# A delta-rule attention and expert layer: square sums in halves, statistics and ranking moved, inverse turned ahead of an expert pair

## The chip, the cores and the metric

The kernel runs on one core of a Trainium2 chip. The metric is device time in microseconds (us), the median of several executions; lower is better.

## The reference

Input is 4 batches of 512 tokens with 256 channels, in float32. One layer computes:

```
q, k, v = silu(conv4(x @ Wq)), silu(conv4(x @ Wk)), silu(conv4(x @ Wv))   # 8 heads of 32
q, k = l2norm(q), l2norm(k);  beta = sigmoid(x @ Wb)
step:  u = beta * (v - k S);  S = S + k u^T;  o = q S          # delta rule over 512 tokens
o = o * rsqrt(mean(o * o) + 1e-5) * norm_w                     # per head
x = layernorm(x + o @ Wo)
probs = softmax(x @ Wr); top 2 of 8, weights divided by their sum
x = layernorm(x + sum_e weight_e * ((silu(x @ Wg_e) * (x @ Wu_e)) @ Wd_e))
```

## The kernel before

The recurrence is cut into 16 chunks of 32 tokens; each of the 32 pairs of head group and chunk has a 32x32 triangular system per head, inverted on VectorE by doubling blocks (2, 4, 8, 16). While attention of batch b is computed, the experts of batch b-1 run in 32 numbered steps (4 token tiles of 8 experts) spread between the parts; batch 0 has no experts beside it, and the experts of batch 3 run alone at the end. An expert step is three float32 products on TensorE for each half of the channels, two activations on ScalarE, and for each second step a multiplication on VectorE. Within the last inversion level (`invert_large`) VectorE calls `step()` to do some of these multiplications; the table `AT_STAGE` says how many steps each call takes. When the inverse is complete, VectorE turns it (line 1044, tile `flipped`), and TensorE, which does expert steps 2 to 15 first, then begins the solve. At the end of a batch the output is normalised, projected, added to x and normalised again; the router's logits then give the expert weights `cw`, which the first experts' activations wait for.

Of the kernel before, what the change touches and what calls it, by code (L numbers as in the profile page):

```python
# [29 lines left out]
ALU = mybir.AluOpType  # L30
# [22 lines left out]
HELD = 8  # L53


DVE_PREPARE, DVE_INVERT, DVE_MIX, DVE_OUT = 10, 42, 63, 16
V_ADDS = HG * (TAPS - 1)


# [5 lines left out]
def blocks(ap):  # L65
    return ap.rearrange("p (g i) -> p g i", i=C)
# [7 lines left out]
def build(nc, x, wq, wk, wv, wb, cq, ck, cv, norm_w, wo, wr, wg, wu, wd, out):  # L74
# [9 lines left out]
    with ctx:  # L84
# [110 lines left out]
        def due(table, n):  # L195
# [18 lines left out]
            sq_done rs_done kn_done Rk_done Rv_done qn_done knf_done rhs1_done mm1_done pt_done A_done  # L214
            high_done TT_done mm2_done wu_done mm4_done m_done n_done
            mm3_done qe_done pu_done mt_done qet_done s_done rec_done o_ready
            otok_done sqo_done on_done of_done wo_ready x1_done pm_done down_done x2_done
            x2T_ready x2T_hi_done x2T_lo_done lg_ready lm_done exp_done cw_done
            gu_ready gated h_done hT_ready hT_done y1_done out_ok
            setup roots_done dve_0 dve_p dve_i dve_a dve_y pool_a stats_done""".split()  # L220
# [1 line left out]

        AT_STAGE = [2, 2, 2, 2, 2, 1, 1, 2]
        SOLVE = 16
        NORM = 32

# [6 lines left out]
        def after_recurrence(prepares):  # L235
            return SOLVE + 8 if prepares else SOLVE + 10
# [4 lines left out]
        def Y3(k, size):  # L241
            return Y[:, k * size * size:(k + 1) * size * size].rearrange("p (i j) -> p i j", j=size)

        def cube(buffer, at, rows, columns, depth):
            return buffer[:, at:at + rows * columns * depth].rearrange("p (i c j) -> p i c j", c=columns, j=depth)
# [23 lines left out]
        def steps(step, first, last):  # L269
            if step:  # L270
                for n in range(first, last):
                    step(n)
# [279 lines left out]
        def _(act):  # L552
# [72 lines left out]
                        between(4 + r // 2)  # L625
                between(6)

            def normalise_o(b):
                act.wait_ge(s["otok_done"], HG * (b + 1))
                act.activation(sqo, otok, ACT.Square).then_inc(s["sqo_done"], 1)  # L630

            def x2_split(b):
                if b is not FIRST:
# [40 lines left out]
            def body(b, prepares, step):  # L674
                if prepares:
                    x_split(b + 1)
                steps(step, EARLY, SOLVE)
                if step is None:
                    high_parts(1)
                    high_parts(2)  # L680
                take_solved(b, step, prepares)
                if prepares:
                    silu(b + 1, 0)
                    silu(b + 1, 1)
                    square(b + 1, 0)
                    square(b + 1, 1)
                    silu(b + 1, 2)
                    square(b + 1, 2)
                for c in range(1, NC - 1):
                    if step and expert_at(c, prepares):  # L690
                        step(expert_at(c, prepares))
                first = after_recurrence(prepares)
                steps(step, first, first + 1)
                normalise_o(b)
                steps(step, first + 1, first + 3)
                if prepares:
                    take_p(b + 1)
                steps(step, first + 3, STEPS)
                x2_split(b)
                exponential(b)  # L700
                steps(lambda n: experts(b, n), 0, EARLY)
# [82 lines left out]
        def _(dve):  # L784
# [187 lines left out]
            def invert_level(b, size, step):  # L972
                pairs = C // (2 * size)
                for half in range(2):
                    step()
                    own_i.wait()
                    for k in range(pairs):
                        lo, mid, end = 2 * k * size, (2 * k + 1) * size, (2 * k + 2) * size
                        products = cube(prod, k * size ** 3, size, size, size)
                        if half == 0:  # L980
                            own_i(multiply(dve, products, A3[:, mid:end, lo:mid], X3[:, lo:mid, lo:mid]))
                        else:
                            own_i(multiply(dve, products, X3[:, mid:end, mid:end], Y3(k, size)))
                    step()
                    own_i.wait()
                    for k in range(pairs):
                        lo, mid, end = 2 * k * size, (2 * k + 1) * size, (2 * k + 2) * size
                        o3 = Y3(k, size) if half == 0 else X3[:, mid:end, lo:mid]
                        own_i(dve.tensor_reduce(o3, cube(prod, k * size ** 3, size, size, size), AX.X, ALU.add))

            def halves_of_8(b):
                pairs = [(k, 2 * k * Q, (2 * k + 1) * Q, (2 * k + 2) * Q) for k in range(2)]
# [138 lines left out]
            def take_output(b):  # L1131
                for hg in range(HG):
                    dve.wait_ge(s["o_ready"], HG * b + hg + 1)
                    dve.wait_ge(s["pu_done"], 4 * (b + 1))
                    gs = slice(hg * NC, (hg + 1) * NC)
                    dve.tensor_tensor(blocks(otok)[:, gs, :], pa[:, 2 + hg, :].rearrange("p (c n) -> p c n", n=C), PU[:, gs, :], ALU.add).then_inc(s["otok_done"], 1)

            def roots(b):


                dve.wait_ge(s["sqo_done"], b + 1)
                own(dve.tensor_reduce(so, blocks(sqo), AX.X, ALU.add))
                own.wait()
                so3 = so.rearrange("p (r c) -> p r c", r=HG)
                own(dve.scalar_tensor_tensor(so3, so3, 1.0 / DH, along(o_eps[:, b % 2, :], NC), ALU.mult, ALU.add))
                own.wait()
                rsqrt(own, so, io, to, ro)
# [8 lines left out]
            def add_x(b):  # L1156
                dve.wait_ge(s["ld_res"], 16 * (b + 1))
                for t in range(TT):
                    dve.wait_ge(s["wo_ready"], TT * b + t + 1)
                    ins = dve.tensor_tensor(x1[:, t, :], pa[:, t, 0:D], xres[:, t, :], ALU.add)  # L1160
                    if t == TT - 1:
                        ins.then_inc(s["x1_done"], 1)
                    else:
                        own(ins)

            def layer_norm(b):

                own.wait()
                dve.wait_ge(s["x1_done"], b + 1)
                for t in range(TT):  # L1170
                    own(dve.bn_stats(stats[:, 2 * TT + t, :], x1[:, t, :]))
                own.wait()
                normalisers(own, slice(2 * TT, 3 * TT))
                if b >= 2:
                    dve.wait_ge(s["st_out"], 16 * (b - 1))
                for t in range(TT):
                    ins = dve.tensor_scalar(x2[:, b % 2, t, :], x1[:, t, :], mv[:, 2 * TT + t, 0:1], ln_r[:, 2 * TT + t:2 * TT + t + 1], ALU.subtract, ALU.mult)
                ins.then_inc(s["x2_done"], 1)
# [23 lines left out]

            def route(b):
                k3, k4 = (P, TT, E), (P, TT, E, E)
                dve.wait_ge(s["exp_done"], b + 1)
                own(dve.tensor_reduce(row[:, 1, :], pr[:], AX.X, ALU.add))
                own.wait()
                own(dve.reciprocal(row[:, 2, :], row[:, 1, :]))
                own.wait()
                own(dve.tensor_tensor(pr[:], pr[:], row[:, 2, :].unsqueeze(2).broadcast_to(k3), ALU.mult))  # L1210
                own.wait()

                mine, other = pr[:].unsqueeze(3).broadcast_to(k4), pr[:].unsqueeze(2).broadcast_to(k4)
                own(dve.tensor_tensor(pair, other, mine, ALU.is_gt))
                own(dve.tensor_tensor(tie, other, mine, ALU.is_equal))
                own.wait()
                own(dve.tensor_tensor(tie, tie, before[:].unsqueeze(1).broadcast_to(k4), ALU.mult))
                own.wait()
                own(dve.tensor_tensor(pair, pair, tie, ALU.add))
                own.wait()  # L1220
                own(dve.tensor_reduce(rank[:], pair, AX.X, ALU.add))
                own.wait()
                own(dve.scalar_tensor_tensor(rank[:], rank[:], TOP - 0.5, pr[:], ALU.is_lt, ALU.mult))
                own.wait()
                own(dve.tensor_reduce(row[:, 1, :], rank[:], AX.X, ALU.add))
                own.wait()
                own(dve.reciprocal(row[:, 2, :], row[:, 1, :]))
                own.wait()
                dve.tensor_tensor(cw[:, b % 2, :, :], rank[:], row[:, 2, :].unsqueeze(2).broadcast_to(k3), ALU.mult).then_inc(s["cw_done"], 1)  # L1229
                assert b is LAST or own.n == DVE_MIX, own.n  # L1230
# [45 lines left out]
            def body(b, prepares, step):  # L1276
# [9 lines left out]
                    x_split(b + 1)  # L1286
                invert_large(b, within_inversion)
                assert own_i.n == DVE_INVERT, own_i.n
                take_solved(b, step, prepares)
                recurrence(b, step, prepares)  # L1290
                take_output(b)
# [83 lines left out]
```

## Time and profile before

| what | before |
|---|---|
| time, median of 3 | 611.72 us (610.02 to 615.26) |
| profiled execution, its time | 614.59 us |
| its span | 612.7 us |
| mean granted TensorE clock | 0.839 of full speed |
| TensorE busy (matmul) | 438.1 us, 71% |
| VectorE busy | 398.8 us, 65% |
| ScalarE busy | 213.8 us, 35% |
| chain that ended last | TensorE 52%, VectorE 35%, ScalarE 6% |

Busy shares are means over stages with different limits. The chain that ended last is followed back from the last instruction, at each step to what released it. An idle time with an arrow names the work that ended it; in the list of waits the numbers are the total, how many, and the longest.

### The profile page before, as it was taken

The page shows a single profiled execution, that of the slowest core. Times are in us where ns is not written, and L with a number is a line of the kernel's source. Part 1 is how long each engine was busy: PE and PEld are TensorE (multiplying, and loading weights), DVE is VectorE, ACT ScalarE, POOL GpSimd, SP SyncE. Part 2 cuts the span into 40 slices and gives each one's busy share as a digit, 9 for nine tenths or more (in the row PEclk, how much of TensorE's full clock was granted, in tenths as well). Part 3 has the DMA queues.
Part 4 walks back from the last instruction along what each step waited for, and adds up shares of the span by engine and source line. Part 5 has one row for each costly group of instructions (what it writes and reads, how often), then busy time and mean ns, then how long its engine had stood idle before and what let it go on. Part 6 is the DMA issues. An engine that isn't in the chain of part 4 may idle for free.

```text
span 612.7 us, 17183 instructions
## 1 busy us (share of the span) xinstructions
PE 438.1 (71%) x7672; PEld 385.8 (63%) x7672; DVE 398.8 (65%) x892; ACT 213.8 (35%) x486; POOL 54.8 (9%) x52
## 2 busy tenths in 40 slices
PE   3505008724539796999879787899697987879994
PEld 2405007614439685778779666788696866779993
DVE  4694993686885837768878677868687332763223
ACT  1622202540024327424244255232342421334441
POOL 2403600220100004001000022010000000000000
PEclk9956558955857998789969896899798989979997
DMA  5032300010000000200000101000001000001001
GB/s 152 0 106 56 111 0 3 3 50 24 2 0 0 2 4 2 60 14 2 2 0 1 37 4 37 2 3 2 0 1 52 22 3 4 0 1 35 1 1 35
DMA packets 14825, 12.79 MB, mean 21 GB/s; under 512 B 2080, under 2 KB 14752, under 8 KB 14752
## 3 DMA queue, kind: packets, MB, share of 16 engines
q1 hardware_dynamic: 13200, 11.67, 6.2%
q8 instruction: 60, 0.98, 0.7%
q10 hardware_dynamic: 1552, 0.03, 0.1%
q14 instruction: 13, 0.11, 0.1%
HBM read 9.60 MB, written 2.10 MB: 19 GB/s over the span
## 4 chain that ended last, share of the span: by engine, by line
PE 52%; DVE 35%; ACT 6%; issue 5%; DMA 1%; DVEq 0%; ACTq 0%
PE pa L344 14%; PE py L500 10%; PE pg L336 8%; PE pg L337 6%; PE pg L338 6%; DVE big L255 3%; PE ph L490 3%; DVE y L873 2%; DVE tok L914 2%; DVE h L1241 2%; PE pa L465 2%; DVE systems L1041 1%; DVE flipped L1044 1%; ACT v_prods L567 1%; DVE systems L1091 1%
## 5 line engine op out<-in xcount | busy, mean ns | idle before, releaser
L336 PE MATMUL pg<-gu_hi,x2T_hi 128*128 128x352 f32 x256 | 101.1, 395 | 13.6 <-ACT uc L652 8.7
L337 PE MATMUL pg<-gu_lo,x2T_hi 128*128 128x352 f32 x256 | 89.5, 350 | 0.0
L338 PE MATMUL pg<-gu_hi,x2T_lo 128*128 128x352 f32 x256 | 89.2, 348 | 0.0
L649 ACT ACTIVATE sg<-pg 128x176 f32<-128x176 f32 x128 | 40.5, 316 | 136.1 <-PE pg L338 136.1
L500 PE MATMUL py<-wd_all,hT 128*128 128x256 f32 x352 | 87.1, 392 | 0.0
L1241 DVE TENSOR_TENSOR h<-sg,uc 128x352 f32<-128x352 f32 x64 | 35.2, 553 | 65.4 <-ACT uc L652 65.4
L500 PEld LDWEIGHTS py<-wd_all,hT 128*128 128x128 f32 x352 | 67.9, 199 | 8.2 <-issue 0.2
L336 PEld LDWEIGHTS pg<-gu_hi,x2T_hi 128*128 128x128 f32 x256 | 53.6, 209 | 17.5 <-ACT uc L652 9.7
L344 PE MATMUL pa<-R,flipped 32*32 32x64 f32 x1024 | 21.9, 258 | 47.9 <-DVE flipped L1044 47.9
L337 PEld LDWEIGHTS pg<-gu_lo,x2T_hi 128*128 128x128 f32 x256 | 54.0, 211 | 0.6
L338 PEld LDWEIGHTS pg<-gu_hi,x2T_lo 128*128 128x128 f32 x256 | 53.8, 210 | 0.0
L652 ACT ACTIVATE uc<-pg,cw 128x176 f32<-128x176 f32 x128 | 51.4, 402 | 6.4 <-DVE cw L1229 6.4
L344 PEld LDWEIGHTS pa<-R,flipped 32*32 32x32 f32 x1024 | 20.6, 135 | 50.5 <-issue 50.5
L735 POOL TENSOR_TENSOR y<-y,v_prods 128x511 f32<-128x511 f32 (+2 forms) x24 | 27.6, 1148 | 216.2 <-ACT v_prods L567 214.9
L344 PE MATMUL pa<-systems,zb 32*32 32x32 f32 x896 | 21.0, 216 | 34.2 <-DVE systems L1091 27.2
L873 DVE SCALAR_TENSOR_TENSOR y<-pg,taps,y 128x511 f32<-128x511 f32 (+2 forms) x36 | 27.0, 749 | 24.2 <-ACT y L561 23.4
L344 PEld LDWEIGHTS pa<-systems,zb 32*32 32x32 f32 x896 | 14.4, 122 | 44.9 <-DVE systems L1091 31.0
L344 PE MATMUL pa<-right,tok 32*32 32x64 f32 x1024 | 21.8, 249 | 25.3 <-DVE right L935 22.6
L344 PEld LDWEIGHTS pa<-right,tok 32*32 32x32 f32 x1024 | 19.8, 129 | 27.6 <-issue 27.6
L344 PEld LDWEIGHTS pa<-R,tok 32*32 32x32 f32 x2048 | 29.9, 105 | 7.6 <-issue 7.6
L660 ACT ACTIVATE hT<-ph 128x512 f32<-128x512 f32 (+1 forms) x48 | 27.0, 563 | 21.0 <-PE ph L490 21.0
L344 PE MATMUL pa<-R,tok 32*32 32x64 f32 x2048 | 33.4, 215 | 1.3 <-issue 1.1
(191 smaller groups left out, 763.7 us busy)
## 6 DMA issues: line engine op xcount, KB each, us to landing
y<-in_L_attn_hidden_states SPq DMA_DIRECT2D x8, 512.0 KB, 3.9
out_x<-x SPq DMA_DIRECT2D x4, 512.0 KB, 3.0
h<-in_L_ffn_Wg SPq DMA_DIRECT2D x8, 176.0 KB, 2.5
h<-in_L_ffn_Wu SPq DMA_DIRECT2D x8, 176.0 KB, 2.7
wd_all<-in_L_ffn_Wd SPq DMA_DIRECT2D x1, 1408.0 KB, 7.9
big<-in_L_attn_Wk SPq DMA_DIRECT2D x1, 256.0 KB, 4.4
big<-in_L_attn_Wq SPq DMA_DIRECT2D x1, 256.0 KB, 4.7
big<-in_L_attn_Wv SPq DMA_DIRECT2D x1, 256.0 KB, 5.0
```

The source lines that it names most:

```text
L255: return eng.tensor_tensor(out4, left.unsqueeze(2).broadcast_to(k4), right.unsqueeze(1).broadcast_to(k4), ALU.mult)
L336: pe.matmul(dst, a_hi, b_hi, start=first, stop=False)
L337: pe.matmul(dst, a_hi, b_lo, start=False, stop=False)
L338: return pe.matmul(dst, a_lo, b_hi, start=False, stop=last)
L344: ins = pe.matmul(dst[rows], left[rows, g * C:g * C + C], right[rows], start=True, stop=True)
L500: last = pe.matmul(py[:, 0:D], hT[:, at, f - f0, :], wd_all[:, f, :], start=f == 0, stop=f == FT - 1)
L649: act.activation(sg[:, n % HELD, :], pg[e % 2][:, 0:I], ACT.Silu)
L652: act.activation(uc[:, n % HELD, :], pg[e % 2][:, I:2 * I], ACT.Copy, scale=cw[:, m % 2, t, e:e + 1]).then_inc(s["gated"], 1)
L660: act.activation(hT[:, k % 2, 0:f1 - f0, :], ph[:, 0:(f1 - f0) * P].rearrange("p (f n) -> p f n", n=P), ACT.Copy).then_inc(s["hT_done"], 1)
L735: pool.tensor_tensor(at, at, v_product(b, hg, shift)[:, 0:T - shift], ALU.add).then_inc(s["v_added"], 1)
L873: ins = dve.scalar_tensor_tensor(at, proj_bank(b, TILES.index((j, hg)))[:, 0:T - shift], taps[:, j, hg, TAPS - 1 - shift:TAPS - shift], at ...
L1241: dve.tensor_tensor(h[:, (e - 1) * I:(e + 1) * I], g2, u2, ALU.mult).then_inc(s["h_done"], 1)
```

## The change

The squares of the output are computed and summed in two halves, one for each head group, as each half of the output comes. The statistics of a residual tile follow the addition of that tile. The ranking compares logits in place of probabilities and needs the exponential only after it; the softmax's division is left out, since the two chosen weights are divided by their sum. The level of size 4 sums its first products in one reduction. In the last inversion level the table of expert steps starts one call later, and a ninth call behind the turn of the inverse takes steps 14 and 15.

```diff
-DVE_PREPARE, DVE_INVERT, DVE_MIX, DVE_OUT = 10, 42, 63, 16
+DVE_PREPARE, DVE_INVERT, DVE_MIX, DVE_OUT = 10, 39, 62, 16
...
-        AT_STAGE = [2, 2, 2, 2, 2, 1, 1, 2]
+        AT_STAGE = [0, 2, 0, 2, 2, 2, 2, 2, 2]
...
-            def normalise_o(b):
-                act.wait_ge(s["otok_done"], HG * (b + 1))
-                act.activation(sqo, otok, ACT.Square).then_inc(s["sqo_done"], 1)
+            def square_o(b, part):
+                act.wait_ge(s["otok_done"], HG * b + part + 1)
+                n = slice(part * T, (part + 1) * T)
+                act.activation(sqo[:, n], otok[:, n], ACT.Square).then_inc(s["sqo_done"], 1)
...
                 first = after_recurrence(prepares)
+                square_o(b, 0)
                 steps(step, first, first + 1)
-                normalise_o(b)
+                square_o(b, 1)
...
-                    for k in range(pairs):
-                        lo, mid, end = 2 * k * size, (2 * k + 1) * size, (2 * k + 2) * size
-                        o3 = Y3(k, size) if half == 0 else X3[:, mid:end, lo:mid]
-                        own_i(dve.tensor_reduce(o3, cube(prod, k * size ** 3, size, size, size), AX.X, ALU.add))
+                    if half == 0:
+                        own_i(dve.tensor_reduce(Y[:, 0:pairs * size * size], prod[:, 0:pairs * size ** 3].rearrange("p (n j) -> p n j", j=size), AX.X, ALU.add))
+                    else:
+                        for k in range(pairs):
+                            lo, mid, end = 2 * k * size, (2 * k + 1) * size, (2 * k + 2) * size
+                            own_i(dve.tensor_reduce(X3[:, mid:end, lo:mid], cube(prod, k * size ** 3, size, size, size), AX.X, ALU.add))
...
                     dve.tensor_tensor(blocks(otok)[:, gs, :], pa[:, 2 + hg, :].rearrange("p (c n) -> p c n", n=C), PU[:, gs, :], ALU.add).then_inc(s["otok_done"], 1)
+                    dve.wait_ge(s["sqo_done"], HG * b + hg + 1)
+                    own(dve.tensor_reduce(so[:, gs], blocks(sqo)[:, gs, :], AX.X, ALU.add))
...
-                dve.wait_ge(s["sqo_done"], b + 1)
-                own(dve.tensor_reduce(so, blocks(sqo), AX.X, ALU.add))
...
-                    ins = dve.tensor_tensor(x1[:, t, :], pa[:, t, 0:D], xres[:, t, :], ALU.add)
-                    if t == TT - 1:
-                        ins.then_inc(s["x1_done"], 1)
-                    else:
-                        own(ins)
+                    own(dve.tensor_tensor(x1[:, t, :], pa[:, t, 0:D], xres[:, t, :], ALU.add))
+                    own.wait()
+                    own(dve.bn_stats(stats[:, 2 * TT + t, :], x1[:, t, :]))
...
-                own.wait()
-                dve.wait_ge(s["x1_done"], b + 1)
-                for t in range(TT):
-                    own(dve.bn_stats(stats[:, 2 * TT + t, :], x1[:, t, :]))
...
-                dve.wait_ge(s["exp_done"], b + 1)
-                own(dve.tensor_reduce(row[:, 1, :], pr[:], AX.X, ALU.add))
-                own.wait()
-                own(dve.reciprocal(row[:, 2, :], row[:, 1, :]))
-                own.wait()
-                own(dve.tensor_tensor(pr[:], pr[:], row[:, 2, :].unsqueeze(2).broadcast_to(k3), ALU.mult))
-                own.wait()
-
-                mine, other = pr[:].unsqueeze(3).broadcast_to(k4), pr[:].unsqueeze(2).broadcast_to(k4)
+                mine, other = lg2[:].unsqueeze(3).broadcast_to(k4), lg2[:].unsqueeze(2).broadcast_to(k4)
...
                 own(dve.tensor_reduce(rank[:], pair, AX.X, ALU.add))
                 own.wait()
+                dve.wait_ge(s["exp_done"], b + 1)
                 own(dve.scalar_tensor_tensor(rank[:], rank[:], TOP - 0.5, pr[:], ALU.is_lt, ALU.mult))
...
                 invert_large(b, within_inversion)
                 assert own_i.n == DVE_INVERT, own_i.n
+                within_inversion()
                 take_solved(b, step, prepares)
```

## Rows read from the trace of the kernel before

**Rows 1.** Timeline of batch 2's inversion: start us, us, work [idle <-releaser]

```profile
318.21 0.53 DVE L1241 TENSOR_TENSOR h<-sg,uc 128x352 f32<-128x352 f32 x1 [2.31 <-ACT uc L652]
...
337.42 0.42 DVE L1245 TENSOR_TENSOR x<-py,x 128x256 f32<-128x256 f32 x1
...
338.64 1.90 DVE L1044 STREAM_TRANSPOSE flipped<-systems 128x1024 f32<-128x1024 f32 x1
```

**Rows 2.** List of waits: who waited for whom, total us, times, longest us

```profile
PE pa L344 <- DVE flipped L1044: 47.9, 4, 35.6
...
PE pg L336 <- ACT uc L652: 8.7, 3, 4.1
```

**Rows 3.** Timeline of batch 2's ranking, and batch 3's sum of squares

```profile
435.57 0.19 DVE L1201 TENSOR_TENSOR routing<-lg,routing 128x32 f32<-128x32 f32 x1
...
436.72 0.42 DVE L1214 TENSOR_TENSOR routing<-routing 128x256 f32<-128x256 f32 x1
...
520.61 1.22 DVE L1142 TENSOR_REDUCE ss<-big 128x32 f32<-128x1024 f32 x1 [1.13 <-ACT big L630]
```

More of the change, by code:

```diff
@@ L216, in build @@
             mm3_done qe_done pu_done mt_done qet_done s_done rec_done o_ready
-            otok_done sqo_done on_done of_done wo_ready x1_done pm_done down_done x2_done
+            otok_done sqo_done on_done of_done wo_ready pm_done down_done x2_done
             x2T_ready x2T_hi_done x2T_lo_done lg_ready lm_done exp_done cw_done
```

## The prediction

> Where the change acts, the kernel is bound by a relay between VectorE and TensorE. In batches 1 to 3 TensorE finishes the interleaved expert products and then stands until VectorE has turned the inverse: 47.9 us of waiting in all, 35.6 in batch 0, which has no experts to interleave, so about 4.1 us in each of the other three [rows 2].
>
> The change takes the last pair, with a residual addition and its statistics, from ahead of that turn: 338.64 less 337.42, 1.2 us. It also puts the copy and the first product ahead of the pair that VectorE stood 2.31 us for, and gives later pairs more lead [rows 1]. Together that covers the 4.1 us; beyond it TensorE's own products are the limit. Displaced work meets slack in the solve. I count 4.0 us three times, 12.0 us.
>
> Ranking on the logits lets VectorE go from line 1201, ended at 435.76, straight to line 1214, which began at 436.72: 0.95 us [rows 3]. TensorE waits for the weighted activations behind it, 8.7 us in three waits [rows 2], and a like wait stands in batch 0, so 0.95 four times, 3.8 us.
>
> Halving squares and their sum saves about 1.1 us, half the square and half of the 1.22 us reduction [rows 3], only in batch 3, where the chain passes through it. Statistics beside the residual tiles and the merged reductions end where TensorE is still busy with expert products: nothing.
>
> The sum is 16.9 us; I take 16 for losses at new meeting points.
>
> Strongest way to the other side: TensorE is granted its lower clock for longer, and if a fifth of the 768 expert products then step at 0.29 us instead of 0.16, 20 us come back and the time is 616 us.
>
> Predicted 596 us, range 590 to 603; faster by over 1% 0.91, within 1% 0.06, slower by over 1% 0.03.

## The result and the profile after

The kernel became faster, and by more than was forecast.

| what | before | after |
|---|---|---|
| time, median | 612.75 us (610.02 to 615.26, 4 runs) | 588.59 us (588.07 to 591.11, 4 runs) |
| ratio | | 0.9636, 95% interval 0.9588 to 0.9683 |
| span of the profiled execution | 612.7 us | 586.3 us |
| mean granted TensorE clock in it | 0.839 | 0.845 |
| TensorE busy (matmul) | 438.1 us | 430.7 us |
| VectorE busy | 398.8 us | 399.0 us |

Ratios and their intervals are estimated from the runs, with slow executions (over 1.5% above the fastest of the same kernel) left out, and need not equal the quotient of the two medians, which is 0.961 here.

VectorE does as much as before and TensorE's list of products is the same; what went is waiting, and 7.4 us of TensorE's busy time. The list of waits of the changed kernel (who waited for whom, total us, times, longest us) answers to [rows 2]:

```profile
PE pa L344 <- DVE flipped L1048: 37.3, 3, 36.9
...
PE pg L336 <- ACT uc L653: 4.6, 3, 3.7
```

Of the 47.9 us that TensorE stood for the turned inverse, 37.3 are left, and 36.9 of these are batch 0, where no expert runs beside the inversion. In batches 1 to 3 the wait is practically gone. Before the change it was followed by slow products; here is the first work of the solve of batch 2 before:

```profile
340.69 3.40 PE L344 MATMUL pa<-R,flipped 32*32 32x64 f32 x128 [4.10 <-DVE flipped L1044]
```

Besides the 2.31 us in [rows 1], VectorE stood three more times for a pair's activations within that inversion:

```profile
323.61 0.53 DVE L1241 TENSOR_TENSOR h<-sg,uc 128x352 f32<-128x352 f32 x1 [0.68 <-ACT uc L652]
...
327.39 0.53 DVE L1241 TENSOR_TENSOR h<-sg,uc 128x352 f32<-128x352 f32 x1 [1.06 <-ACT uc L652]
...
329.76 0.52 DVE L1241 TENSOR_TENSOR h<-sg,uc 128x352 f32<-128x352 f32 x1 [0.72 <-ACT uc L652]
```

The timeline of the changed kernel answers to [rows 1] and [rows 3] (start us, us, engine, line, operation, out<-in, idle before it):

```profile
322.14 2.28 DVE L1045 TENSOR_REDUCE systems<-big 128x128 f32<-128x2048 f32 x1
324.34 0.51 DVE L1232 TENSOR_TENSOR h<-sg,uc 128x352 f32<-128x352 f32 x1
324.77 2.06 DVE L1048 STREAM_TRANSPOSE flipped<-systems 128x1024 f32<-128x1024 f32 x1
326.46 0.33 PE L338 MATMUL pg<-gu_hi,x2T_lo 128*128 128x352 f32 x1
326.68 0.40 DVE L1236 TENSOR_TENSOR x<-py,x 128x256 f32<-128x256 f32 x1
326.98 1.99 PE L344 MATMUL pa<-R,flipped 32*32 32x64 f32 x128 [0.19 <-DVE flipped L1048]
327.60 0.52 DVE L1232 TENSOR_TENSOR h<-sg,uc 128x352 f32<-128x352 f32 x1
...
420.17 0.19 DVE L1199 TENSOR_TENSOR routing<-lg,routing 128x32 f32<-128x32 f32 x1
420.28 0.42 DVE L1204 TENSOR_TENSOR routing<-lg 128x256 f32<-128x256 f32 x1
...
494.68 0.69 DVE L1140 TENSOR_TENSOR zb<-pa,big 128x512 f32<-128x512 f32 x1 [1.45 <-PE pa L344]
...
496.07 0.69 DVE L1142 TENSOR_REDUCE ss<-big 128x16 f32<-128x512 f32 x1 [0.70 <-ACT big L631]
...
500.30 1.25 DVE L1155 STREAM_TRANSPOSE zb<-big 128x1024 f32<-128x1024 f32 x1
```

The residual addition and the last pair (326.68 and 327.60) now stand behind the turn, and TensorE goes from its last expert product (ended 326.79) to the solve with 0.19 us of idle. From the copy at 308.29 to the end of the turn at 326.83 VectorE doesn't stand for an activation any more. The ranking's first comparison follows line 1199 at once.

Two kinds of stretches hold most of the difference. In the next two answers, the first three rows are the solves of batches 1 to 3, from the first product with the turned inverse to VectorE's turn of `Qe`; the last three go from the expert weights `cw` of batches 0 to 2 to the end of the following turn. Columns: stretch, length, busy us (count) of TensorE, its weight loads, VectorE, ScalarE and GpSimd, then the granted TensorE clock, DMA share and GB/s. Before:

```profile
213.93:240.88 26.95, 24.47 (x810) 20.10 (x810) 13.76 (x24) 12.21 (x25) 3.44 (x3) 0.94 0.01 4
340.69:367.50 26.81, 24.45 (x810) 19.99 (x810) 17.16 (x41) 11.96 (x25) 3.44 (x3) 0.94 0.07 24
467.13:494.98 27.85, 27.19 (x843) 24.45 (x843) 10.58 (x33) 10.27 (x27) 0.00 (x0) 0.95 0.14 41
183.73:213.78 30.05, 25.80 (x141) 24.72 (x141) 21.86 (x24) 12.88 (x38) 0.00 (x0) 0.89 0.00 1
312.95:340.54 27.59, 22.96 (x121) 22.02 (x121) 21.74 (x26) 12.34 (x37) 0.00 (x0) 0.87 0.00 1
439.55:466.98 27.43, 22.80 (x121) 21.86 (x121) 20.49 (x24) 11.37 (x35) 0.00 (x0) 0.87 0.00 1
```

The same stretches after the change:

```profile
210.36:235.68 25.32, 22.73 (x810) 18.32 (x810) 14.82 (x28) 13.05 (x28) 3.50 (x4) 1.00 0.01 4
326.98:352.30 25.32, 22.83 (x810) 18.52 (x810) 18.27 (x48) 12.93 (x28) 3.44 (x3) 1.00 0.08 25
445.87:471.91 26.04, 25.84 (x844) 23.11 (x843) 11.75 (x38) 10.78 (x29) 0.00 (x0) 1.00 0.15 44
185.11:210.20 25.09, 24.76 (x141) 23.59 (x141) 20.39 (x22) 12.05 (x36) 0.00 (x0) 0.92 0.00 1
305.43:326.83 21.40, 20.62 (x123) 19.14 (x121) 20.36 (x21) 11.72 (x35) 0.00 (x0) 1.00 0.00 1
423.09:445.59 22.50, 21.81 (x120) 21.14 (x121) 19.27 (x19) 10.61 (x33) 0.00 (x0) 0.89 0.00 1
```

From weights to turn the three stretches lose 4.96, 6.19 and 4.93 us, 16.1 in sum. The solves lose 1.63, 1.49 and 1.81, 4.9 in sum, with the granted clock at 1.00 in place of 0.94 or 0.95. The first 6.5 us behind the weights of batches 1 and 2, first before and then after, show the clock there (0.50 and 0.50, then 1.00 and 0.61):

```profile
312.95:319.45 6.50, 5.82 (x20) 5.82 (x21) 3.17 (x7) 3.25 (x10) 0.00 (x0) 0.50 0.00 0
439.55:446.05 6.50, 5.82 (x20) 5.82 (x21) 1.93 (x5) 2.27 (x8) 0.00 (x0) 0.50 0.00 0
305.43:311.93 6.50, 5.76 (x37) 5.21 (x35) 5.49 (x8) 4.85 (x15) 0.00 (x0) 1.00 0.00 0
423.09:429.59 6.50, 5.81 (x24) 5.81 (x24) 4.55 (x6) 2.76 (x9) 0.00 (x0) 0.61 0.00 0
```

### The profile page after: what moved, and what is told of

It reads as the page before. It is cut to its first block, busy times and chain, and to the rows that moved or that the text cites. A ratio compares the mean times of both kernels' runs of the same rounds, so it can differ in the third digit from the quotient of the medians.

```text
span 586.3 us, 17167 instructions
## 1 busy us (share of the span) xinstructions
PE 430.7 (73%) x7672; PEld 377.8 (64%) x7672; DVE 399.0 (68%) x872; ACT 214.1 (37%) x490; POOL 54.2 (9%) x52
## 4 chain that ended last, share of the span: by engine, by line
PE 48%; DVE 40%; ACT 6%; issue 4%; DMA 1%; DVEq 0%; ACTq 0%
PE pa L344 12%; PE py L500 11%; PE pg L336 7%; PE pg L337 6%; PE pg L338 5%; DVE y L875 4%; DVE big L255 4%; PE ph L490 3%; DVE tok L916 2%; DVE h L1232 2%; PE pa L465 2%; ACT y L561 1%; ACT v_prods L567 1%; DVE Y L1034 1%; DVE systems L1095 1%
## 5 line engine op out<-in xcount | busy, mean ns | idle before, releaser
L336 PE MATMUL pg<-gu_hi,x2T_hi 128*128 128x352 f32 x256 | 98.8, 386 | 8.4 <-ACT uc L653 4.6
L338 PE MATMUL pg<-gu_hi,x2T_lo 128*128 128x352 f32 x256 | 87.5, 342 | 0.0
L337 PE MATMUL pg<-gu_lo,x2T_hi 128*128 128x352 f32 x256 | 87.4, 342 | 0.0
L336 PEld LDWEIGHTS pg<-gu_hi,x2T_hi 128*128 128x128 f32 x256 | 51.9, 203 | 12.7 <-ACT uc L653 5.8
L337 PEld LDWEIGHTS pg<-gu_lo,x2T_hi 128*128 128x128 f32 x256 | 52.3, 204 | 0.6
L338 PEld LDWEIGHTS pg<-gu_hi,x2T_lo 128*128 128x128 f32 x256 | 52.0, 203 | 0.0
L344 PE MATMUL pa<-R,flipped 32*32 32x64 f32 x1024 | 17.6, 227 | 37.3 <-DVE flipped L1048 37.3
L344 PEld LDWEIGHTS pa<-R,flipped 32*32 32x32 f32 x1024 | 16.3, 113 | 39.9 <-issue 39.9
```

The costliest lines, as they stand in the source:

```text
L336: pe.matmul(dst, a_hi, b_hi, start=first, stop=False)
L337: pe.matmul(dst, a_hi, b_lo, start=False, stop=False)
L338: return pe.matmul(dst, a_lo, b_hi, start=False, stop=last)
L344: ins = pe.matmul(dst[rows], left[rows, g * C:g * C + C], right[rows], start=True, stop=True)
```

## The experiments

All times are medians beside the kernel before on the same chip: 611.87 us in the first four experiments, 611.4 us in the last two.

**The turn alone** (label turn_only): only the table and the ninth call, on the kernel before.

```diff
-        AT_STAGE = [2, 2, 2, 2, 2, 1, 1, 2]
+        AT_STAGE = [0, 2, 0, 2, 2, 2, 2, 2, 2]
...
                 assert own_i.n == DVE_INVERT, own_i.n
+                within_inversion()
```

> The kernel before with the new table of expert steps and the ninth call behind the turn, and nothing else of the change. Theory A (TensorE's wait for the turned inverse, and a solve that no longer starts after an idle stretch): 4.1 us of wait and 1.4 us of solve in each of batches 1 to 3, so about 16.5 us off, 595 us; the first expert products after the expert weights still run 6 us at the lower clock. Rival B (the new order of the pairs is by itself why the stretch from weights to turn became 5.1 to 6.4 us shorter in the changed kernel): 5.5 and 1.4 us three times, 21 us off, 591 us, with no help from the ranking.

Measured: 592.99 us (588.50 to 598.73, 4 runs), ratio 0.9661 (0.9591 to 0.973). Its list of waits, and then its windows: two of 6.5 us that begin with the expert weights of batches 1 and 2, and the three solves.

```profile
PE pa L344 <- DVE flipped L1044: 37.0, 1, 37.0
```

```profile
306.84:313.34 6.50, 5.82 (x26) 5.76 (x27) 5.49 (x8) 3.83 (x12) 0.00 (x0) 0.74 0.00 0
427.23:433.73 6.50, 5.81 (x20) 5.81 (x21) 4.56 (x6) 2.27 (x8) 0.00 (x0) 0.50 0.00 0
211.29:237.25 25.96, 23.21 (x811) 18.70 (x810) 14.88 (x27) 13.10 (x28) 3.46 (x3) 1.00 0.02 4
329.17:355.35 26.18, 23.69 (x811) 18.88 (x810) 18.38 (x46) 12.72 (x27) 3.45 (x3) 1.00 0.07 24
450.75:476.61 25.86, 25.67 (x844) 23.10 (x843) 11.76 (x39) 10.88 (x29) 0.00 (x0) 1.00 0.15 45
```

The waits of batches 1 to 3 are gone, the solves run at 1.00, and the expert products behind the weights still begin at the lower clock, as theory A said. The time lies between the two theories' (595 and 591), with an interval that holds both; so it shows that the turn carries most of the gain, and does not settle A against B. The trace leans to A: from weights to turn its three stretches lost 4.29, 5.52 and 4.16 us, where the whole change lost 4.96, 6.19 and 4.93, so some 2.1 us of that gain need the rest of the change.

**Only the last pair behind the turn** (label last_pair): the early part of the table as before.

```diff
-        AT_STAGE = [2, 2, 2, 2, 2, 1, 1, 2]
+        AT_STAGE = [2, 2, 2, 2, 2, 1, 1, 0, 2]
...
                 assert own_i.n == DVE_INVERT, own_i.n
+                within_inversion()
```

> The kernel before with the old table up to step 13 and only steps 14 and 15 moved behind the turn (table 2, 2, 2, 2, 2, 1, 1, 0, 2). Theory A1 (the last pair is only what lies between the last reduction and the turn, 1.2 to 1.4 us): 4 us off, 608 us, and TensorE still waits some 2.7 us for each turn. Rival A2 (moving the last pair is what the whole gain hangs on): 12 us off or more, 600 us or less, with no wait for the turn left.

Measured: 609.1 us, ratio 0.995 (0.9914 to 0.9986). The first product of the solve in batch 2, from its timeline:

```profile
337.83 2.46 PE L344 MATMUL pa<-R,flipped 32*32 32x64 f32 x101 [3.00 <-DVE flipped L1044]
```

The wait falls from 4.10 to 3.00 us in each of the three batches, 3.3 us in all: theory A1. Moving the last pair is the smaller part; the rest needs the earlier pairs to come one or two calls later too. The 3.00 us that are left still have the lower clock behind them: the 128 first products of the three solves took 3.43, 3.19 and 3.63 us.

**The ranking alone** (label route_only): on the kernel before, `route` compares `lg2`, without the sum, reciprocal and multiplication, and waits for the exponential after the ranks.

```diff
-                mine, other = pr[:].unsqueeze(3).broadcast_to(k4), pr[:].unsqueeze(2).broadcast_to(k4)
+                mine, other = lg2[:].unsqueeze(3).broadcast_to(k4), lg2[:].unsqueeze(2).broadcast_to(k4)
...
+                dve.wait_ge(s["exp_done"], b + 1)
                 own(dve.scalar_tensor_tensor(rank[:], rank[:], TOP - 0.5, pr[:], ALU.is_lt, ALU.mult))
```

> The kernel before with only the ranking on logits. Theory A (VectorE sets the turn, so only the ranking's own path gets shorter): 1.05 us in each of four batches, 4.2 us off, 607.5 us, and TensorE waits longer for the turn if its clock is better. Rival C (a shorter wait for the weights gives TensorE its higher clock, and that alone pays): 10 us off, 602 us.

Measured: 607.53 us, ratio 0.9972 (0.9925 to 1.0019). Its windows in the same order as those of the turn alone, and a row of its list of waits:

```profile
312.37:318.87 6.50, 5.82 (x37) 5.69 (x38) 4.87 (x7) 4.87 (x16) 0.00 (x0) 0.98 0.00 0
435.87:442.37 6.50, 5.81 (x37) 5.71 (x38) 3.61 (x5) 4.05 (x14) 0.00 (x0) 1.00 0.00 0
214.68:242.66 27.98, 25.66 (x810) 20.93 (x810) 13.85 (x24) 11.96 (x25) 3.44 (x3) 0.90 0.02 4
337.39:365.96 28.57, 26.05 (x810) 21.03 (x810) 17.18 (x41) 12.09 (x25) 3.44 (x3) 0.90 0.07 22
460.84:489.05 28.21, 28.00 (x843) 25.36 (x843) 10.57 (x34) 10.29 (x27) 0.00 (x0) 0.91 0.15 41
```

```profile
PE pa L344 <- DVE flipped L1044: 49.3, 4, 37.0
```

The experts behind the weights now run at 0.98 and 1.00, but the wait for the turn is as long as before ((49.3 - 37.0) / 3 = 4.1 us; the longer wait that theory A allowed for did not come), and the solves behind it run at 0.90 or 0.91 and take 1.0, 1.8 and 0.4 us longer. The time is theory A's, and its interval holds 1.

**The turn alone, with the wait for the weights filled** (label turn_fill): as the first, and six products whose result nobody reads.

```diff
                     x_transposes(b + 1)
+                if step:
+                    for _ in range(6):
+                        pe.matmul(pa[:, 3, 0:D], ident[:], wo_all[:, 0, :], start=True, stop=True)
                 steps(step, EARLY, SOLVE)
```

> The kernel with the turn alone, and six products of 128 by 128 on 128 by 256, whose result nobody reads, on TensorE while it waits for the expert weights in batches 1 to 3; the ranking is the old one. Theory A (the extra gain of the changed kernel is TensorE's granted clock in the first expert products after the wait): the higher clock is granted soon after the wait, about 2 us a batch, 4 to 6 us less than with the turn alone, about 590 us. Rival B (order of the pairs, not the clock): no faster than with the turn alone, or slower by what the six products delay the first expert.

Measured: 596.02 us (594.50 to 597.55, 4 runs), ratio 0.9735 (0.9684 to 0.9786), no faster than with the turn alone. The windows behind the weights of batches 1 and 2, and the fill behind batch 0:

```profile
310.74:317.24 6.50, 6.50 (x40) 6.19 (x39) 5.49 (x8) 4.36 (x13) 0.00 (x0) 1.00 0.00 0
427.93:434.43 6.50, 5.81 (x37) 5.71 (x38) 5.45 (x7) 4.04 (x14) 0.00 (x0) 1.00 0.01 3
```

```profile
190.90 2.32 PE L522 MATMUL pa<-wo_all,ident 128*128 128x256 f32 x10
```

The clock did what theory A said: 1.00 where the turn alone had 0.74 and 0.50, and from weights to the end of the turn the stretch took 21.41 and 20.53 us against 22.07 and 23.27. But behind batch 0 no such wait exists (there the first experts themselves come after it), so the fill is pure delay, and that stretch took 26.84 us against 25.76. In the profiled executions the three stretches sum to 2.3 us less, and other stretches took it back (the spans are 592.6 and 592.3 us). Theory A's mechanism is seen, its time is not.

**The wait for the turn filled** (label wait_fill): on the kernel before, whose order and waits stay.

```diff
+                if step:
+                    for _ in range(16):
+                        pe.matmul(pa[:, 3, 0:D], ident[:], wo_all[:, 0, :], start=True, stop=True)
                 pe.wait_ge(s["TT_done"], b + 1)
```

> The kernel before, with 16 products of 128 by 128 on 128 by 256, whose result nobody reads, on TensorE while it waits for the turn of the inverse in batches 1 to 3; order and wait stay. Theory A (the solve of the changed kernel is shorter because TensorE no longer stood idle ahead of it, so its clock stays at the higher level): granted clock 1.00 in the solve in place of 0.94, 1.5 us less a batch, about 4.5 us off, 607 us. Rival D (the solve is shorter because VectorE comes to it with other work left): solve stretches of 27 to 28 us at 0.94 as before, 611 us or more.

Measured: 614.13 us, ratio 1.0042 (1.0007 to 1.0077). From the timeline of batch 1, then the windows of the three solves from their first products:

```profile
211.50 7.07 PE L404 MATMUL pa<-wo_all,ident 128*128 128x256 f32 x32
218.50 1.99 PE L344 MATMUL pa<-R,flipped 32*32 32x64 f32 x128
```

```profile
218.50:244.49 25.99, 23.32 (x811) 18.68 (x810) 13.94 (x24) 12.07 (x25) 3.46 (x3) 1.00 0.01 4
345.70:372.17 26.47, 23.06 (x811) 18.66 (x810) 14.88 (x28) 12.60 (x26) 3.45 (x3) 1.00 0.07 24
471.56:497.43 25.87, 25.61 (x844) 23.04 (x843) 8.27 (x21) 10.29 (x27) 0.00 (x0) 1.00 0.15 45
```

The fill was sized wrongly: 16 products became 32 instructions and 7.07 us, and in batch 1 the solve began 2.8 us after the turn had ended (215.68), about the same in the others; so the kernel got a little slower. Yet the solve itself, with VectorE's order as before, runs at 1.00 and is 0.96, 0.34 and 1.98 us shorter than before. So its clock comes from TensorE's not standing idle ahead of it: theory A against D, in the stretch and not in the total. How much shorter the solve is says less, since the late start also gave VectorE and ScalarE 2.8 us to get ahead; but the first 128 products take 1.99 us here, as in the changed kernel.

**The change without the turn** (label no_turn): the changed kernel with the old table and no ninth call.

```diff
-        AT_STAGE = [0, 2, 0, 2, 2, 2, 2, 2, 2]
+        AT_STAGE = [2, 2, 2, 2, 2, 1, 1, 2]
...
-                within_inversion()
```

> The changed kernel with the old table of expert steps and without the call behind the turn; ranking, squares, statistics and the merged reductions stay as changed. Theory A (the turn is the main cause): the wait of 4.1 us and the solve behind it at the lower mean clock come back in three batches, 607 us, within 2 us of the kernel with the ranking alone (607.5 us), since halved squares bring about 1 us and the rest nothing. Rival E (the parts of the rest add up to what the ranking and the turn don't explain): 603 us or less.

Measured: 608.05 us, ratio 0.9953 (0.9911 to 0.9996). A row of its list of waits:

```profile
PE pa L344 <- DVE flipped L1048: 50.1, 4, 37.8
```

The wait is back, (50.1 - 37.8) / 3 = 4.1 us, and the time is within 0.6 us of the ranking alone: theory A. The solves behind the wait run at 0.89 or 0.90. Squares, statistics and merged reductions are together worth nothing that these runs can tell from zero.

## Why the prediction was right in direction and too small

The main cause is the inverse's earlier turn (the turn is VectorE's transposition of the finished inverse, with which TensorE's solve begins; a pair is VectorE's multiplication for two expert steps). In the kernel before, TensorE ended its expert products and stood about 4.1 us in each of batches 1 to 3 until VectorE had worked off the residual addition, the statistics and the last pair and then turned the inverse. With the new order alone the kernel took 592.99 us against 611.87, a ratio of 0.9661; the whole change has 0.9636. With the whole change except that order it took 608.05 us, a ratio of 0.9953.

Point by point, with the differences of stretches read from one profiled execution of each kernel:

- *The wait for the turn, forecast 12.0 us.* It went from 4.09, 4.10 and 4.09 us to 0.17, 0.19 and practically nothing: about 11.9 us. Right. That it takes both halves of the reordering, the last pair behind the turn and the earlier pairs later, was right too: with the last pair alone moved behind the turn the wait only fell to 3.0 us, and the kernel took 609.1 us. The rest comes from putting the earlier pairs one or two calls later, so that VectorE computes where it stood for a pair's activations: in batch 2 it stood 2.31, 0.68, 1.06 and 0.72 us for them before, and not at all after. The Trainium skill, page "TensorE: Matmul & The Clock Gate", section "Architectural detail: the array is 16× 32×32, not 1× 128×128", says that VectorE takes its instructions strictly in order; the trace agrees, since before the change the turn began at 338.64, behind the pair, though the last reduction of the inverse had ended at 337.51.
- *The work put behind the turn meets slack in the solve.* Right: the solves did not get longer. They got shorter.
- *The ranking, forecast 3.8 us.* From the logits to the expert weights each of the four batches lost 1.05 us (4.44 to 3.39 us in batch 0), 4.2 us, a little more than forecast. Alone the ranking brought 4.3 us in the medians, 607.53 us, with an interval of the ratio that reaches 1.
- *The halved squares, forecast 1.1 us, in batch 3 only.* From the second half of the output to the turn of the normalised output, batch 3 went from 6.59 us (518.79 to 525.38) to 5.62 us (494.68 to 500.30): 0.97 us in the trace. Right in the stretch; the total can't show it.
- *Statistics and merged reductions, forecast nothing.* Right as far as can be told. From the output projection to the split of its transposed result, where the statistics lie, batches 1 and 2 took 11.26 us before and after, TensorE being at the experts' last products nearly until then. The merged reductions lie ahead of that and no run has them alone; with them, the squares and the statistics beside the ranking the kernel took 608.05 us, with the ranking alone 607.53.
- *The strongest way to the other side, a lower TensorE clock for longer and 616 us.* Its subject was right and its sign wrong.

The step that failed is the sum itself, 16.9 us, of which 16 were taken, where 24 were measured: 588.59 us lies 1.4 us under the forecast range of 590 to 603 (by the ratio, 0.9636 of 612.75 us, it would be 590.4, at the edge). It took durations of TensorE's work as fixed and counted only waits. The missing term is the granted clock behind the waits that went, and it has two parts. First the solve: behind the 4.1 us wait it ran at a mean of 0.94 to 0.95, and the 128 products of its first part took 3.61, 3.40 and 3.33 us in the three batches; without the wait they took 1.99 us each, 4.4 us less together, and the whole solve ran at 1.00. The three solves lost 1.63, 1.49 and 1.81 us, 4.9 us together. The Trainium skill, page "TensorE: Matmul & The Clock Gate", section "Why this matters for your kernels", warns of idle gaps between bursts of products, since the clock falls back to the lower of its two levels; this trace agrees, with the 3.40 us behind a wait of 4.10 us and the 1.99 us without it. Second the experts behind the weights: the granted clock in the first 6.5 us went from 0.50 to 1.00 in batch 1 and from 0.50 to 0.61 in batch 2, and the expert products ended 1.03, 2.28 and 0.71 us sooner after the weights of batches 0 to 2, 4.0 us together. Waits, 11.9, both clock terms, 8.9, ranking, 4.2, and squares, 1.0, make 26.0 us of the 26.4 us between the two spans. That this comes out so closely is in part luck: of what stands outside these terms, everything ahead of the ranking of batch 0 took 2.4 us longer in the profiled execution after the change, and later stretches, mostly the recurrences, took 2.8 us less.

How firm this is: that the solve's clock hangs on TensorE's idle time ahead of it is shown by a kernel that kept the old order and only filled the wait with products nobody reads; its solves ran at 1.00, their first 128 products took 1.99 us, and they were 0.3 to 2.0 us shorter, though the fill overran the turn's end by some 2.8 us and the kernel as a whole took 614.13 us against 611.4. That the experts' clock hangs on the wait for the weights is shown by filling that wait on top of the new order: 1.00 in place of 0.74 and 0.50, in the two batches that have the wait; but this kernel took 596.02 us, not less than 592.99: the fill delayed batch 0 by 1.1 us, and other stretches gave the rest back, which no run explains. So the clock term is read from stretches; no kernel isolated its microseconds in the total. The second part is the less firm one. The wait for the weighted activations fell from 3.2 to 0.5 us in batch 1 but only from 4.1 to 3.7 us in batch 2, though the ranking got shorter by the same 1.05 us in both. In batch 1 the rest came from TensorE itself: from the split of the transposed output to the weights it was granted 0.63 in place of 0.83, so that its products there took 7.88 us in place of 6.41 and filled the wait.

In the stretches the ranking's gain needs the new order. With the ranking alone the experts behind the weights of batches 1 and 2 began at 0.98 and 1.00 and ended 2.7 and 2.6 us sooner, but VectorE's chain followed TensorE's last expert, the wait stayed 4.1 us, and the solve behind it ran at 0.90 or 0.91, up to 1.8 us longer. The totals show no more than a sum: 18.9 us with the order alone and 4.3 us with the ranking alone make 23.2 us, where the whole change brought 24.2.

## What to carry to other kernels

When one engine stands for a short operation of another, look at what is queued ahead of that operation and not needed by it, and also at where the other engine itself stood earlier for work it could have done later; here the second was worth more than the first, some 9 of the 12 us of waiting. When a wait of TensorE goes, price the products behind it again at the higher of the clock levels that the trace shows, and don't count the wait alone. Neither filler tried here made the kernel faster: a filler for a wait must be sized from the recorded instructions, and placed only where that wait exists.

## What the hardware showed that was not expected

- A float32 product of 128x128 on 128x256 is recorded as two instructions: 16 of them became 32, which took 7.07 us at the higher clock.
- The same wait of 4.1 us did not leave the same clock behind it: the three solves ran at 0.94, 0.94 and 0.95 in the kernel before, at 0.90, 0.90 and 0.91 with the ranking alone, and at 0.90, 0.90 and 0.89 with the whole change except the new order. The clock ahead of the wait doesn't explain it: from the weights to the end of the turn it was 0.88 ahead of the last of these solves, and 0.87 in the kernel before. The reason stays open.
- VectorE's turn of the inverse took 1.90 or 1.91 us in all 20 cases in which TensorE stood idle (in eight profiled executions), 2.04 to 2.07 us in all nine beside expert products, and 1.96 or 1.97 us in all three beside a fill of products that nobody reads. What the two engines share there was not tested.
